# Softmax maxima and sums of a graph kernel kept in a PSUM bank

**Profile.** One profiled execution on the slowest core, in us unless ns is written; L12 is line 12 of the kernel. 1 busy time (PEld: TensorE's weight loads), 2 busy tenths in 40 slices (PEclk: granted clock), 3 DMA queues, 4 the chain that ended last, 5 costly groups with the idle time before them and its releaser, 6 DMA issues.

```text
span 4149.6 us, 60943 instructions
## 1 busy us (share of the span) xinstructions
PE 2992.4 (72%) x9533; PEld 1978.9 (48%) x9533; DVE 1399.7 (34%) x2788; ACT 508.4 (12%) x942; POOL 2929.5 (71%) x3079
## 2 busy tenths in 40 slices
PE   8997878777767677677666666666666666666669
PEld 3443655555544444444444444444444444444447
DVE  7885323222222222222223333233333333333332
ACT  3442001010000000000011111111111111111110
POOL 0676677777777777777777777777777777777740
PEclk9998999999888888888888887788888877888889
DMA  7899345566444444444443433433334333333326
GB/s 217 291 322 249 123 134 185 188 190 193 151 139 130 139 140 129 140 139 130 136 126 112 116 116 113 116 113 116 116 113 116 116 113 115 115 113 114 114 87 178
DMA packets 280682, 601.63 MB, mean 145 GB/s; under 512 B 91849, under 2 KB 156385, under 8 KB 268002
## 3 DMA queue, kind: packets, MB, share of 16 engines
q0 software_dynamic: 146688, 400.75, 33.4%
q1 hardware_dynamic: 117598, 186.55, 13.3%
q10 hardware_dynamic: 16004, 11.01, 0.9%
HBM read 460.02 MB, written 138.04 MB: 144 GB/s over the span
## 4 chain that ended last, share of the span: by engine, by line
POOL 50%; issue 21%; PE 18%; DMA 6%; DVE 4%; ACTq 1%; POOLq 0%; ACT 0%; DVEq 0%; SPq 0%
POOL messages L674 50%; PE ps_q L1527 8%; PE ps_sum L1613 6%; DMA messages<-table,rows_now 5%; PE ps_q L1812 2%; DVE table_out L1061 1%; DVE h_block L1296 1%; DMA messages<-table,edge_row 1%; ACTq L399 0%; DVE rows_now L1221 0%; DMA table<-table_out 0%; PE ps_q L1658 0%; PE ps_tr L1513 0%; DVE h_block L1302 0%; DVE carry L1304 0%
## 5 line engine op out<-in xcount | busy, mean ns | idle before, releaser
L674 POOL DMA_INDIRECT messages<-table,rows_now x2784 | 2667.1, 958 | 861.8 <-issue 823.9
L1613 PE MATMUL ps_sum<-messages,onehot 128*128 128x256 f32 x5984 | 1833.2, 462 | 1003.2 <-DMA messages<-table,rows_now 958.8
L1613 PEld LDWEIGHTS ps_sum<-messages,onehot 128*128 128x128 f32 x5984 | 1316.9, 229 | 1503.0 <-DMA messages<-table,rows_now 1109.5
L1527 PE MATMUL ps_q<-w_rel,x_t 128*128 128x512 f32 x1568 | 696.5, 597 | 0.6 <-ACT x_t L833 0.6
L1296 DVE TENSOR_TENSOR h_block<-ps_sum,carry 128x256 f32<-128x256 f32 x98 | 41.6, 425 | 1303.6 <-PE ps_sum L1613 1269.1
L1527 PEld LDWEIGHTS ps_q<-w_rel,x_t 128*128 128x128 f32 x1568 | 297.7, 193 | 337.4 <-issue 331.2
L1222 DVE TENSOR_TENSOR onehot<-ps_tr,edge_col 128x2048 f32<-128x2048 f32 x196 | 449.1, 2291 | 0.0
L1061 DVE TENSOR_TENSOR table_out<-ps_q,bias 128x512 f32<-128x512 f32 x392 | 268.2, 690 | 443.4 <-PE ps_q L1527 428.6
L848 ACT ACTIVATE table_out<-table_out 128x512 f32<-128x512 f32 x392 | 238.9, 626 | 752.5 <-DVE table_out L1061 416.1
L1302 DVE TENSOR_TENSOR h_block<-h_block,ps_sum 64x256 f32<-64x256 f32 x98 | 41.6, 424 | 652.9 <-PE ps_sum L1613 652.9
L674 POOL DMA_INDIRECT messages<-table,edge_row x208 | 197.6, 950 | 83.2 <-issue 61.9
(11 more groups left out here) (194 smaller groups left out, 1232.4 us busy)
## 6 DMA issues: line engine op xcount, KB each, us to landing
table<-table_out SPq DMA_DIRECT2D x96, 1024.0 KB, 4.7
carried<-table SPq DMA_DIRECT2D x4480, 1.0 KB
carried<-table ACTq DMA_DIRECT2D x4480, 1.0 KB
messages<-table,rows_now POOLq DMA_INDIRECT x2784
spilled_messages<-messages SPq DMA_DIRECT2D x24, 640.0 KB, 6.1
messages<-spilled_messages SPq DMA_DIRECT2D x120, 128.0 KB, 3.0
w_rel<-slice_weights_t SPq DMA_DIRECT2D x50, 256.0 KB, 3.7
slice_weights_t<-weights_t SPq DMA_DIRECT2D x49, 256.0 KB, 2.6
```

Of the source, the lines that this page charges most:

```text
L674: pool.indirect_dma_start(out=target, out_offset=None, in_=table, in_offset=bass.IndirectOffsetOnAxis(ap=rows, axis=0)).then_inc(semaphore ...
L1527: last = mm(ps_q[c][:, :], x_t[:, slot, k * P:(k + 1) * P], w_rel[:, k, c * bank:(c + 1) * bank], start=(k == 0), stop=(k == 1))
L1613: last = mm(ps_sum[h][:, 0:dim], onehot[:, h, t, :], source, start=(t == 0), stop=(t == tiles[-1]))
```

**Timings so far.**

- time, median of 3 runs: 4149.65 us (4148.72 to 4153.98)
- the profiled execution: its time, its span: 4151.78 us, 4149.6 us
- busy over the span: PE, GpSimd (POOL), VectorE (DVE), ScalarE (ACT): 72%, 71%, 34%, 12%
- second layer's sums, 2080 to 3920 us: busy PE, POOL, DVE, ACT: 1218.94, 1394.04, 584.62, 205.70 us
- chain of waits from 3000 to 3120 us: POOL gathers, issue, DMA of the gathers, PE sums: 60.0%, 20.9%, 10.3%, 6.7%

**Computes.**

```python
x = x + _L0_gnn_ref(_layernorm(x), W0, b0, W1, b1, edge_index, edge_type)   # 200000 edges, dim 256
...
# twice: xt = einsum('ni,rio->rno', x, W); msg = relu(xt[edge_type, src] + b)
#        x = segment_sum(msg, dst)
x_mid = (x @ W_x + b_x).reshape(B, N, H, D).transpose(0, 2, 1, 3)           # H = 8, D = 64
slice_weights = softmax((x_mid @ W_slice + b_slice) / temp, axis=-1)        # G = 64
slice_token = einsum('bhnc,bhng->bhgc', fx_mid, slice_weights)
...
out_x = einsum('bhgc,bhng->bhnc', out_slice, slice_weights)
```

**Modification.** In the buffers `main`, the maxima and the sums (8 columns each, 128 partitions) move from two SBUF tiles to columns 0 to 15 of the PSUM bank `ps_tr`. The reductions (L1272, L1280) and the reciprocal (L1281) write there, and the subtraction (L1273) and the multiplication (L1282), 128x512 each, read that operand from there and the other from SBUF. `last_main` keeps the SBUF tiles, and `side` is unchanged.

```diff
         main = Ffn(x2[:, :], xn2[:, :], logits[:, :], slice_w[:, :], weights_t[:, :],
-                   head_max[:, :], head_sum[:, :], ps_x, ps_x, 0)
+                   ps_tr[:, 0:heads], ps_tr[:, heads:2 * heads], ps_x, ps_x, 0)
         side = Ffn(spare[:, 0:dim], spare[:, dim:2 * dim + 1], *(
             spare[:, n * inner:(n + 1) * inner] for n in range(2, 5)),
             spare[:, 5 * inner:5 * inner + heads], spare[:, 6 * inner:6 * inner + heads], ps_sum[0], ps_tr, 0)
-        last_main = main._replace(ps_tr=ps_sum[1], x_t_slot=1)
+        last_main = main._replace(head_max=head_max[:, :], head_sum=head_sum[:, :], ps_tr=ps_sum[1], x_t_slot=1)
```

**Outcome.** About level: a run takes 0.22% less time than it did.

The changed kernel takes 4145.09 us (median of 22 runs, 4138.27 to 4148.86) beside 4154.13 us for the kernel before in 22 runs that stand against them. The ratio is 0.9978, with a 95% interval of 0.9972 to 0.9985: some 9 us less, or 6 to 12 by the interval.

What follows compares the result with a forecast made beforehand. GpSimd's row of indirect gathers was taken to bound the second layer's sums; of about 17 us held, 11 us lay in the wide instructions and about 9 us would arrive, giving 4141 us, range 4132 to 4152 us.

Steps and rivals of the forecast that it cites:

- GpSimd sets the pace, and VectorE's durations don't reach the end: In the second layer's sums, GpSimd is busy 1,394 of 1,840 us issuing gathers, VectorE only a third of the stage.
- A gather is held until an SBUF-only instruction ends, and one already under way is not: VectorE instructions with both operands in SBUF hold GpSimd: a gather 0.26 us into the subtraction took 1.26 us, 0.31 us long.
- The size, some 17 us of held time over the 48 blocks and two thirds of it, 11 us, in the wide instructions: 1,263 gathers at 962 ns instead of about 950; the subtraction and multiplication, 1.4 us of a block, get about two thirds.
- the two shorter SBUF-only additions: VectorE instructions lasting 0.85 us of a block together, given the held time outside the two wide instructions.
- About 80% of it arrives, 9 us: GpSimd and its issue time are some 80% of this stage's chain of waits, so about 9 of 11 us arrive.
- The way to be slower, 0.05 us more on each of five instructions: Reductions, reciprocal and wide instructions slower from PSUM delay the one-hot matrices and gathers: 12 us, 4162 us; chance of slower 0.06.

**Why the prediction was right.**

The main cause of the gain is that a VectorE instruction with both tensor operands in SBUF holds an indirect gather that GpSimd starts under it, so that the gather takes up to 1.47 us instead of 0.95, and that GpSimd's row of gathers sets the time of this stage. Before, 33 gathers were held by 10.4 us in all in the two wide instructions, the subtraction of the maxima and the multiplication by the reciprocal sums; after, none was, and the time fell by 0.22%, 9 us. In the two profiles the last 1,500 gathers took 1901.5 us and 1889.0 us, with the same 457 us of pauses between them. With six more such instructions in each block the time rose to 1.0047 of before, and with the same six reading one operand from PSUM it was 0.9972.

The forecast of 4141 us was 9 us below the 4149.65 us that three runs had given for the kernel before. Over 22 runs that kernel took 4154.13 us and the changed one 4145.09. So the gain came out as forecast, and the time itself 4 us above the forecast.

- **GpSimd sets the pace, and VectorE's durations don't reach the end.** Right. The reductions into PSUM became 9 ns longer and the reciprocal 13 ns, and 4.3 us more VectorE work in each block, with a PSUM operand, cost no time.
- **A gather is held until an SBUF-only instruction ends, and one already under way is not.** Right: a start 0.07 us into the instruction gave 1.45 us, 0.27 gave 1.25, and starts before it gave 0.95. It is sharper than was said: start and hold add up to 0.57 us under a 0.69 us instruction and to 0.28 to 0.30 us under one of 0.42 us, so the hold ends some 0.12 us before the instruction does, and a gather that starts later than that is not held. The Trainium skill states under "SBUF — State Buffer", section "Who interferes with whom", that a VectorE instruction with two SBUF inputs contends with a GpSimd instruction that reads SBUF, and one with at most one SBUF input, outside the 2-port modes, doesn't. The trace agrees with both: 126 gathers were held under the six added instructions with two SBUF inputs, none of 141 under the six with one. The same page, in its section "Summary: rules for kernel authors", has the second one to issue block fully until the first finishes; here a gather that had started 0.33 us before a wide instruction took 0.95 us and delayed it by nothing, so in these runs the whole gather did not block.
- **The size, some 17 us of held time over the 48 blocks and two thirds of it, 11 us, in the wide instructions.** Near: all held time was 14.7 us, in part since the usual gather lasts 953 ns and not the 950 from which the forecast counted, and 10.4 us of it lay in the wide instructions, 71%. That the share came out so well is in part luck: the two shorter SBUF-only additions, which no kernel here changes, had 4.0 us before, 2.3 after, and 2.0 to 4.0 over the profiles of the nine kernels.
- **About 80% of it arrives, 9 us, as GpSimd and its issue time are 80% of the chain of waits.** The number came out, the discount is not shown. The gain of 6 to 12 us by the interval holds 9 and does not tell 80% from 100%. In the profiles all of it arrives at the end of the row of gathers: 12.5 us less for 12.5 us less held. With six more SBUF-only instructions in each block, held time in the wide and the added instructions rose from none to 25.9 us and the end moved by 29 us, or by 31 against the same six with a PSUM operand, which speaks for about all too. Why the medians differ by 9 us and not by 10 to 12 these runs don't show.
- **The way to be slower, 0.05 us more on each of five instructions.** It didn't happen: the reductions and the reciprocal grew by 9 to 13 ns, and the wide instructions became 6 and 8 ns shorter.

What the forecast left out is the part that chance of phase plays. A hold depends on where in the instruction a gather starts. With a 0.17 us copy that reads PSUM put ahead of each wide instruction, and every operand left in SBUF, held time fell from 10.4 to 4.35 us and the time to 0.9984 of before. With the maxima alone in PSUM the multiplication's held time rose from 3.75 to 7.2 us, and the ratio was 0.9995. Only with both instructions changed was held time in them zero.

**What to carry to other kernels.**

Where GpSimd issues indirect gathers without a pause, look at the longest of them beside their median, and at what VectorE ran when each long one started: here a median of 953 ns with a tail to 1465 ns was worth 0.22%. An operand that is small and made on VectorE can be kept in free PSUM columns, which takes the instruction out of the gathers' way for some 10 ns more in each small step that writes it. An experiment that shifts such work needs a spacer that is not itself held, as a change of phase alone moved 6 us here.

**What the hardware showed beside.**

- **The hold works the other way too.** In the kernel before with an unused copy of 128x8 inside SBUF put ahead of each wide instruction, the copy took 0.38 to 0.42 us instead of 0.17 where it started 0.52 to 0.57 us after a gather. With such a copy reading PSUM instead, it took 0.165 to 0.167 us each time. In the kernel before itself, a wide instruction that started with a gather, within 0.04 us, took 0.72 to 0.77 us instead of 0.69. A wide SBUF-only instruction that started 0.53 us after a gather was not held, so the copy and the wide instruction meet the gather at different points of it; which accesses those are, these runs don't show. The Trainium skill, in "SBUF — State Buffer", section "Who interferes with whom", counts copies among the instructions that can run in a 2-port mode and then contend with GpSimd, which agrees with the 0.42 us.
- **Holds put two engines in step.** Behind a first hold the next gather often met VectorE at the same point of a block: of the 45 copies inside SBUF ahead of the multiplication, 14 started 0.52 or 0.53 us after a gather and took 0.42 us. With six SBUF-only instructions in a row added to each block, 92 of the 126 held gathers were held by 0.15 to 0.25 us, where single holds spread from 0 to 0.5 us.
